# State-space loop: the skip term's scaling by D on ScalarE in place of GpSimd

## The chip, the cores and the metric

The kernel runs on one core of a Trainium2 chip. A core has five engines with queues of their own, which run side by side and wait for each other by semaphores: TensorE (PE, matrix products into PSUM; PEld is its weight load), VectorE (DVE), ScalarE (ACT), GpSimd (POOL) and SyncE (SP, DMA issue). The metric is the device time of one launch in microseconds (us). TensorE's clock is granted at one of two levels; the profile lists the granted share.

## What is computed

Six layers on a residual stream of 4 x 512 tokens of 256 values, with a layer norm in front of each: an expert layer, a state-space layer, the expert layer again, a second kind of expert layer, attention, and that expert layer again. The change is in the state-space layer, with 32 heads of 64 values in 8 groups and a state of 32 values a group:

```python
zxbcdt = (hidden_states @ W_in + b_in) * mup_vector
...
xBC = jnp.transpose(jax.nn.silu(conv + conv_b[None, :, None]), (0, 2, 1))
x = xBC[..., :D_SSM].reshape(Bb, Ll, H, P)
...
dt = jax.nn.softplus(dt + dt_bias)
a = jnp.exp(dt * -jnp.exp(A_log))
db = dt[..., None, None] * x[..., None] * Bh[:, :, :, None, :]
...
states = lax.associative_scan(combine, (a, db), axis=1)[1]
y = jnp.einsum('blhps,blhs->blhp', states, Ch) + D_param[None, None, :, None] * x
y = y.reshape(Bb, Ll, D_SSM) * jax.nn.silu(z)
yg = y.reshape(Bb, Ll, G, D_SSM // G)
var = jnp.mean(yg * yg, axis=-1, keepdims=True)
y = (yg * lax.rsqrt(var + EPS)).reshape(Bb, Ll, D_SSM) * norm_w
return y @ W_out + b_out
```

The term of the change is `D_param * x`, the skip term.

## The kernel before

`mamba` works group by group (four heads, 256 columns), in each group sequence by sequence (4), and in each sequence in four chunks of 128 tokens, chunks 0 to 3. One chunk of one group is a step; there are 8 x 4 x 4 = 128 steps. The order is written out by hand: `step(it, n)` stands once for each engine, and `rounds` runs it for 32 steps (two groups) a round: three rounds in a loop of the hardware, the fourth written out. The engines work on different steps at the same time, held together by counting semaphores.

In step n:

- PE makes the decays' products (`ps_decay`), the gate z and the scores (`ps_cbz`), and turns x and B of chunk n to token rows in one PSUM bank (`ps_x`, `tokens`). Then it transposes `y_gated` of chunk n-2 (`turn`, L2168), multiplies chunk n-1 (`mix`: decay mix times xdt, L2154; the state's products L2151 and L2160), projects chunk n-3 out, and, in three of four steps, projects a third of the next sequence's x, B and C (`ps_proj`).
- VectorE gates chunk n-2 (`y_gated`, L2294, from `y_sum` and z), runs one tap of the convolution of the next sequence, the scan that makes the decays (L2304), `xdt` = x times dt out of PSUM (L2307), and more taps (L2281; nine a sequence, spread 2, 3, 2, 2 over the chunks). Then `y` of chunk n-1 (L2320, L2324 or L2326), the state (L2331 to L2338), the residual (L2344) and the low part of the transposed y (L2349).
- ScalarE takes a projected third out of PSUM twice (`padded` L2215 and `conv` L2217, both with a scale and a bias of one word a partition), then z and cb, then, once `xdt` has read the bank, B (`b_tok`, L2249) and x (`x_tok`, L2250) of chunk n; then SiLU of the thirds whose taps are done (L2225; B and C apart in chunk 3, L2227 and L2228), the squares of `y_gated` n-2 (L2257) and the high part of its transpose (L2260).
- GpSimd multiplies `mix` = decays times scores (L2044), `x_skip` = x_tok times D (L2049), `xdt_decayed` (L2052), adds `y_sum` = y + x_skip of chunk n-1 (L2059), and makes rstd of chunk n-2 (L2064, L2067). In ten steps of each round it prepares weights too: two products of the next group's weights a step (`prepare`, L1700 to L1713), in steps 3 to 7 and 20 to 24 of the round.

`x_tok`, `x_skip`, `y` and most others have two buffers, used in turn. `wait_apart` waits on a semaphore in an instruction of its own. s_xs counts ScalarE's x, s_yd GpSimd's y_sum, s_xe GpSimd's xdt_decayed. The first taps of a sequence, in the step behind chunk 3, need conv of ScalarE, which needs the projection that PE makes last in chunk 3's step.

Of the kernel before, what the change touches and what calls it, by code (L numbers as in the profile page):

```python
# [14 lines left out]
ALU = mybir.AluOpType  # L15
ACT = mybir.ActivationFunctionType
AX = mybir.AxisListType.X
P = 128
# [48 lines left out]
def wait_apart(eng, sem, value, passed):  # L67

    eng.wait_ge(sem, value)
    eng.sem_inc(passed, 1)  # L70
# [1583 lines left out]
def mamba(nc, M, name, y_rows, w_in, b_in, conv_w, conv_b, a_log, d_param, dt_bias, norm_w, w_out, b_out, mup):  # L1654
# [5 lines left out]
    H, PD, G, S, KW = 32, 64, 8, 32, 4  # L1660
    DS = H * PD
    GF = DS // G
# [5 lines left out]
    with Stage(nc, name) as keep:  # L1668
# [268 lines left out]
        with Stage(nc, name + "m") as s:  # L1937
# [6 lines left out]
            lt = [s.sb(f"decay{j}", [P, HG, P]) for j in range(2)]  # L1944
            cb = [s.sb(f"cb{j}", [P, P]) for j in range(2)]
            mt = [s.sb(f"mix{j}", [P, HG, P]) for j in range(2)]
            xs, xdt, xde, xd, ys, yo, yd, yg = ([s.sb(f"{n}{j}", [P, HG, PD]) for j in range(2)] for n in
                                                ("x_tok", "xdt", "xdt_decayed", "x_skip", "y", "y_off", "y_sum", "y_gated"))
            zs = [s.sb(f"z{j}", [P, GF]) for j in range(4)]
            bt = [s.sb(f"b_tok{j}", [P, S]) for j in range(2)]  # L1950
            state = s.sb("state", [S, HG, PD])
# [34 lines left out]
            def heads_at(it, n):  # L1986

                return bass.ds(it * (2 * HG) + n // (NB * NC) * HG, HG)
# [36 lines left out]
            @block.gpsimd  # L2025
            def _(pool):
                pool.sem_inc(s_xe, 2)
                nc.gpsimd.memset(eps_c[:, :], EPS)
                nc.gpsimd.memset(half_c[:, :], -0.5)
                for j in range(2):  # L2030
# [7 lines left out]
                def step(it, n):  # L2038
                    if there(it, n):
                        slot, b, c = steps[n]  # L2040
                        j = n % 2
                        pool.wait_ge(s_scan, it * N + (n + 2))
                        pool.wait_ge(s_zs, it * N + (n + 2))
                        nc.gpsimd.tensor_tensor(mt[j][:, :, :], lt[j][:, :, :],  # L2044
                                                cb[j][:, :].unsqueeze(1).to_broadcast([P, HG, P]), ALU.mult)\
                            .then_inc(s_mt, 1)
                        wait_apart(pool, s_xs, it * N + (n + 2), s_pool_passed)
                        heads = heads_at(it, n)
                        nc.gpsimd.tensor_tensor(xd[j][:, :, :], xs[j][:, :, :],  # L2049
                                                dsk[:, heads].unsqueeze(2).to_broadcast([P, HG, PD]), ALU.mult)  # L2050
                        pool.wait_ge(s_xdt, it * N + (n + 2))
                        nc.gpsimd.tensor_tensor(xde[j][:, :, :], xdt[j][:, :, :],  # L2052
                                                lt[j][:, :, P - 1:P].to_broadcast([P, HG, PD]), ALU.mult)\
                            .then_inc(s_xe, 1)
                    if there(it, n - 1):
                        p = n - 1
                        pool.wait_ge(s_ys, it * N + (p + 2))
                        pool.wait_ge(s_xe, it * N + (p + 3))
                        nc.gpsimd.tensor_tensor(yd[p % 2][:, :, :], ys[p % 2][:, :, :], xd[p % 2][:, :, :], ALU.add)\  # L2059
                            .then_inc(s_yd, 1)  # L2060
                    if there(it, n - 2):
                        p = n - 2
                        pool.wait_ge(s_sq, it * N + (p + 1))
                        nc.gpsimd.tensor_tensor(ssq[p % 2][:, :], ssq[p % 2][:, :], eps_c[:, :], ALU.add)\  # L2064
                            .then_inc(s_eps, 1)
                        pool.wait_ge(s_eps, it * N + (p + 1))
                        nc.gpsimd.tensor_tensor(rstd[p % 2][:, :], ssq[p % 2][:, :], half_c[:, :], ALU.pow)\  # L2067
                            .then_inc(s_rs, 1)
                    if n in CARRY:
                        slot, a, e = CARRY[n]  # L2070
                        if a == 0:

                            pool.wait_ge(s_o, it * N + (1 if slot else N // 2 + 1))
                        k = 1 if slot else 2
                        prep(pool, slot, it * 2 + 1 if slot else it * 2 + 2, a, e,
                             it * (2 * PREP) + k * PREP, it * 2 + k)
# [127 lines left out]
            def _(act):  # L2204
# [32 lines left out]
                def step(it, n):  # L2237
                    if there(it, n):
                        slot, b, c = steps[n]
                        mm, j = n // NC, n % 2  # L2240
                        if c < UNITS:
# [5 lines left out]
                        act.wait_ge(s_xt, it * N + (n + 1))  # L2247
                        act.wait_ge(s_xdt, it * N + (n + 2))
                        nc.scalar.activation(bt[j][:, :], psX[:, GF:GF + S], ACT.Copy)  # L2249
                        nc.scalar.activation(xs[j][:, :, :], psX[:, 0:GF].rearrange("p (h d) -> p h d", h=HG),  # L2250
                                             ACT.Copy).then_inc(s_xs, 1)
                        if c > 0:
                            unit_out(it, mm + 1, c - 1)
                    if there(it, n - 2):
# [11 lines left out]
            def _(dve):  # L2266
# [22 lines left out]
                def step(it, n):  # L2289
                    if there(it, n - 2):  # L2290
                        p = n - 2
                        dve.wait_ge(s_yd, it * N + (p + 1))
                        dve.wait_ge(s_zs, it * N + (p + 2))
                        nc.vector.tensor_tensor(yg[p % 2][:, :, :], yd[p % 2][:, :, :],  # L2294
                                                zs[p % 4][:, :].rearrange("p (h d) -> p h d", h=HG), ALU.mult)\
                            .then_inc(s_yg, 1)
# [107 lines left out]
```

## Time and profile before

| | us |
|---|---|
| median of 3 runs | 3229.5 (3223.52 to 3233.16) |
| profiled execution, own time | 3228.97 |
| its span, first to last instruction | 3227.2 |
| of it up to the loop's first scan | 421.73 |
| first to last scan of the loop (128 steps) | 865.67 |
| from the last scan to the end | 1939.80 |

| in the 865.67 us of the loop | busy us |
|---|---|
| PE | 852.22 |
| weight loads (PEld) | 607.91 |
| VectorE | 777.01 |
| GpSimd | 676.45 |
| ScalarE | 425.90 |

The times of an instruction are its start and duration; an engine's next one often starts some 0.1 us before the last has ended. The ends of matrix products are modelled, so a busy PE says that PE had work, not that it ran at its peak. In brackets behind a row stands how long the engine had been idle before it, and who ended that. An idle time costs nothing unless its engine is the one that others wait for.

### The profile page before, as it was taken

What the parts mean: (1) busy time and instruction counts of PE and PEld (TensorE: products, weight loads), DVE (VectorE), ACT (ScalarE), POOL (GpSimd) and SP (SyncE); (2) the same over time, 40 slices, a digit from 0 to 9 for tenths busy, and PEclk for the clock granted to TensorE, in tenths of its full rate; (3) what the DMA queues carried; (4) which work ended last, traced back from release to release, by engine and by line L of the source; (5) the groups of instructions that cost most, each with busy time, mean ns of one, the idle gap of its engine ahead of it and who ended that gap; (6) DMA issues with size and microseconds to landing.
All of it is one profiled execution on the core that took longest, in us unless ns stands there. A gap on an engine that the chain in (4) does not pass through costs nothing. (4 is left out here: it accounts for less than half of the span.)

```text
span 3227.2 us, 46333 instructions
## 1 busy us (share of the span) xinstructions
PE 2842.0 (88%) x14360; PEld 1982.8 (61%) x14360; DVE 2060.5 (64%) x3606; ACT 1295.4 (40%) x2866; POOL 1479.0 (46%) x1568
## 2 busy tenths in 40 slices
PE   5996299999999999599759999978898985999998
PEld 2663167667677777266437888855444443788887
DVE  5223679889889989522265555565878875455554
ACT  2221245445445554222132222235888874222222
POOL 3332567777778878133222121114777773121210
PEclk7998689989999999699879999988999996999999
DMA  6113000000000000511211100000000001100000
GB/s 220 43 44 74 14 25 1 14 14 1 14 14 13 1 13 1 191 41 44 68 46 30 30 15 15 1 15 1 1 1 0 0 1 37 30 18 27 15 0 27
DMA packets 113044, 93.62 MB, mean 29 GB/s; under 512 B 58589, under 2 KB 100094, under 8 KB 112838
## 3 DMA queue, kind: packets, MB, share of 16 engines
q1 hardware_dynamic: 101126, 68.29, 7.2%
q0 software_dynamic: 7488, 18.63, 1.8%
q10 hardware_dynamic: 4224, 4.19, 0.4%
q8 instruction: 100, 1.64, 0.2%
q14 instruction: 106, 0.87, 0.1%
HBM read 76.39 MB, written 16.53 MB: 29 GB/s over the span
## 5 line engine op out<-in xcount | busy, mean ns | idle before, releaser
L1407 POOL TENSOR_TENSOR atm_probs_lo<-atm_probs,atm_probs_hi 128x512 fp32r<-128x512 f32 x256 | 330.8, 1307 | 114.4 <-ACT atm_probs_hi L1527 113.2
L534 ACT ACTIVATE f_e_h_hi<-f_e_h 128x512 fp32r<-128x512 f32 x192 | 121.4, 632 | 532.2 <-DVE f_e_h L626 532.2
L496 POOL TENSOR_TENSOR f_e_g_hi<-f_e_raw_g,zero 128x768 fp32r<-128x768 f32 x16 | 24.0, 1501 | 635.6 <-PE f4x_O L76 269.3
L2044 POOL TENSOR_TENSOR ssmm_mix<-ssmm_decay,ssmm_cb 128x512 f32<-128x512 f32 x128 | 187.4, 1464 | 193.8 <-DVE ssmm_decay L2304 192.3
L633 DVE TENSOR_TENSOR f_e_h_lo<-f_e_h,f_e_h_hi 128x512 fp32r<-128x512 f32 x192 | 159.0, 828 | 162.9 <-ACT f_e_h_hi L534 162.9
L2281 DVE SCALAR_TENSOR_TENSOR ssmm_conv<-ssmm_padded,ssm_conv_w_x,ssmm_conv 128x512 f32<-128x512 f32 x198 | 213.4, 1078 | 48.1 <-ACT ssmm_conv L2217 45.8
L1573 DVE TENSOR_REDUCE atm_row_max<-atm_S 128x1 f32<-128x512 f32 x256 | 170.9, 673 | 40.3 <-PE atm_S L1448 40.2
L1526 ACT ACTIVATE atm_probs<-atm_T 128x512 f32<-128x512 f32 x256 | 153.1, 598 | 82.5 <-PE atm_T L1467 81.6
L2304 DVE TENSOR_TENSOR_SCAN ssmm_decay<-ssmm_ps_decay,ssm_delta 128x512 f32<-128x512 f32 x128 | 155.0, 1211 | 0.0
L1527 ACT ACTIVATE atm_probs_hi<-atm_T 128x512 fp32r<-128x512 f32 x256 | 153.5, 600 | 0.0
L2154 PEld LDWEIGHTS ssmm_ps_y<-ssmm_xdt,ssmm_mix 128*128 128x128 f32 x1024 | 130.4, 200 | 33.2 <-issue 33.1
L2154 PE MATMUL ssmm_ps_y<-ssmm_xdt,ssmm_mix 128*128 128x64 f32 x1024 | 145.3, 287 | 0.0
L1467 PE MATMUL atm_T<-atm_q_shifted,atm_k_stack 64*128 64x512 f32 x256 | 132.5, 518 | 2.5 <-ACT atm_probs_hi L1527 2.4
L1448 PE MATMUL atm_S<-atm_k_stack,atm_q_stack 64*128 64x512 f32 x256 | 129.3, 508 | 1.3 <-DVE atm_row_max L1573 1.1
L623 DVE TENSOR_TENSOR f_e_silu<-f6x_U,f_e_silu 128x512 f32<-128x512 f32 x96 | 66.2, 690 | 98.1 <-PE f6x_U L76 98.1
L623 DVE TENSOR_TENSOR f_e_silu<-f4x_U,f_e_silu 128x512 f32<-128x512 f32 x96 | 66.3, 690 | 97.8 <-PE f4x_U L76 97.8
L2049 POOL TENSOR_TENSOR ssmm_x_skip<-ssmm_x_tok,ssm_d_skip 128x256 f32<-128x256 f32 x128 | 125.9, 983 | 0.0
L76 PE MATMUL f4x_O<-f_e_d_hi,f_e_h_hi 128*128 128x256 f32 x384 | 109.4, 285 | 9.2 <-DVE f_e_h_lo L633 9.2
L76 PE MATMUL f6x_O<-f_e_d_hi,f_e_h_hi 128*128 128x256 f32 x384 | 109.4, 285 | 9.1 <-DVE f_e_h_lo L633 9.1
L1478 PE MATMUL atm_C<-atm_probs_hi,atm_v_batch 128*64 128x512 f32 x256 | 113.2, 442 | 0.8 <-ACT atm_raw_ctx L1535 0.4
L2281 DVE SCALAR_TENSOR_TENSOR ssmm_conv<-ssmm_padded,ssm_conv_w_bc,ssmm_conv 64x512 f32<-64x512 f32 x99 | 109.2, 1103 | 2.3 <-ACT ssmm_conv L2217 2.2
L2249 ACT ACTIVATE ssmm_b_tok<-ssmm_ps_x 128x32 f32<-128x32 f32 x128 | 25.2, 197 | 210.0 <-DVE ssmm_xdt L2307 210.0
(679 smaller groups left out, 9139.3 us busy)
## 6 DMA issues: line engine op xcount, KB each, us to landing
f_w_g<-in_L_ffn_w_dram SPq DMA_DIRECT2D x16, 512.0 KB, 8.9
f_w_u<-in_L_ffn_w_dram SPq DMA_DIRECT2D x16, 512.0 KB, 9.7
f_w_d<-in_L_ffn_w_dram SPq DMA_DIRECT2D x16, 512.0 KB, 10.4
f_e_raw_g<-in_L_ffn_wg_dram SPq DMA_DIRECT2D x32, 192.0 KB, 2.6
f_e_raw_u<-in_L_ffn_wu_dram SPq DMA_DIRECT2D x32, 192.0 KB, 3.6
f_e_raw_d<-in_L_ffn_wd_dram SPq DMA_DIRECT2D x16, 384.0 KB, 4.3
ssmn_back<-f_y_rows SPq DMA_DIRECT2D x8, 512.0 KB, 5.7
f4n_back<-f_y_rows SPq DMA_DIRECT2D x8, 512.0 KB, 6.2
```

Source lines behind the costliest of these rows:

```text
L76: last = nc.tensor.matmul(out, lhs[a], rhs[b], start=start and n == 0, stop=stop and n == len(PASSES) - 1, **kw)
L623: nc.vector.tensor_tensor(sg[j][0:k, :], psU[j][0:k, :], sg[j][0:k, :], ALU.mult)\
L633: nc.vector.tensor_tensor(hr[j][1][0:k, :], hf[j][0:k, :], hr[j][0][0:k, :], ALU.subtract)\
L1407: nc.gpsimd.tensor_tensor(pr[j][1][:, :], pT[j][:, :], pr[j][0][:, :], ALU.subtract)\
L1467: nc.tensor.matmul(psT[u % 2][:, :], ks[n % 4][rows, t * P:(t + 1) * P], q2[n % 2][rows, :], start=True, stop=True).then_inc(s_st, 1)
L1526: nc.scalar.activation(pT[j][:, :], psT[u % 2][:, :], ACT.Exp, scale=HD ** -0.5)
L1527: nc.scalar.activation(pr[j][0][:, :], psT[u % 2][:, :], ACT.Exp, scale=HD ** -0.5).then_inc(s_exp, 1)
L1573: nc.vector.tensor_reduce(mx[n % 2][:, u:u + 1], psS[u % 2][:, :], AX, ALU.max).then_inc(s_mx, 1)
L2044: nc.gpsimd.tensor_tensor(mt[j][:, :, :], lt[j][:, :, :], cb[j][:, :].unsqueeze(1).to_broadcast([P, HG, P]), ALU.mult)\
L2154: last = nc.tensor.matmul(psY[:, h * PD:(h + 1) * PD], mt[j][:, h, :], xdt[j][:, h, :], start=True, stop=True)
L2281: nc.vector.scalar_tensor_tensor(acc[j][0:m, :], xr[j][0:m, t:t + L], w[:, col, t], acc[j][0:m, :], ALU.mult, ALU.add).then_inc(s_cv if k ...
L2304: nc.vector.tensor_tensor_scan(lt[j][:, :, :].rearrange("p h i -> p (h i)"), psA[:, :], delta[:, :], 0.0, ALU.mult, ALU.add).then_inc(s_sc ...
```

## The change

ScalarE no longer copies x as it is. It writes `x_skip` itself, head by head: four activations of 128x64 out of the same PSUM bank, each with that head's D as scale (one word a partition of `d_skip`). GpSimd's product and the buffers `x_tok` are gone. Since ScalarE now writes the buffer that GpSimd's y_sum reads, ScalarE waits for y_sum of two steps before (s_yd, which starts at 2 so that the first two steps pass; VectorE's wait on it is raised by 2 to match), and GpSimd waits for s_xs ahead of y_sum instead of behind mix.

```diff
-            xs, xdt, xde, xd, ys, yo, yd, yg = ([s.sb(f"{n}{j}", [P, HG, PD]) for j in range(2)] for n in
-                                                ("x_tok", "xdt", "xdt_decayed", "x_skip", "y", "y_off", "y_sum", "y_gated"))
+            xdt, xde, xd, ys, yo, yd, yg = ([s.sb(f"{n}{j}", [P, HG, PD]) for j in range(2)] for n in
+                                                ("xdt", "xdt_decayed", "x_skip", "y", "y_off", "y_sum", "y_gated"))
...
                 pool.sem_inc(s_xe, 2)
+                pool.sem_inc(s_yd, 2)
...
-                        wait_apart(pool, s_xs, it * N + (n + 2), s_pool_passed)
-                        heads = heads_at(it, n)
-                        nc.gpsimd.tensor_tensor(xd[j][:, :, :], xs[j][:, :, :],
-                                                dsk[:, heads].unsqueeze(2).to_broadcast([P, HG, PD]), ALU.mult)
...
                         pool.wait_ge(s_ys, it * N + (p + 2))
+                        pool.wait_ge(s_xs, it * N + (p + 2))
...
-                        nc.scalar.activation(xs[j][:, :, :], psX[:, 0:GF].rearrange("p (h d) -> p h d", h=HG),
-                                             ACT.Copy).then_inc(s_xs, 1)
+                        wait_apart(act, s_yd, it * N + (n + 1), s_act_passed)
+                        for h in range(HG):
+                            head = bass.ds(it * (2 * HG) + (n // (NB * NC) * HG + h), 1)
+                            last = nc.scalar.activation(xd[j][:, h, :], psX[:, h * PD:(h + 1) * PD], ACT.Copy,
+                                                        scale=dsk[:, head])
+                        last.then_inc(s_xs, 1)
...
-                        dve.wait_ge(s_yd, it * N + (p + 1))
+                        dve.wait_ge(s_yd, it * N + (p + 3))
```

On GpSimd, in a step in which weights are prepared (`ssm_w_z_hi` and `ssm_w_x_hi` are weights), this stands in a row before:

```order
L2044 TENSOR_TENSOR ssmm_mix<-ssmm_decay,ssmm_cb 128x512
L2049 TENSOR_TENSOR ssmm_x_skip<-ssmm_x_tok,ssm_d_skip 128x256
L2052 TENSOR_TENSOR ssmm_xdt_decayed<-ssmm_xdt,ssmm_decay 128x256
L2059 TENSOR_TENSOR ssmm_y_sum<-ssmm_y,ssmm_x_skip 128x256
L2063 REGISTER_ALU
L2064 TENSOR_TENSOR ssmm_mean_square<-ssmm_mean_square,ssmm_eps 128x1
L2067 TENSOR_TENSOR ssmm_rstd<-ssmm_mean_square,ssmm_minus_half 128x1
L1721 REGISTER_ALU
L1713 TENSOR_TENSOR ssm_w_z_hi<-ssm_raw_z,zero 128x512
L1713 TENSOR_TENSOR ssm_w_x_hi<-ssm_raw_x,zero 128x512
```

And in the changed kernel, in the same step:

```order
L2045 TENSOR_TENSOR ssmm_mix<-ssmm_decay,ssmm_cb 128x512
L2049 TENSOR_TENSOR ssmm_xdt_decayed<-ssmm_xdt,ssmm_decay 128x256
L2057 TENSOR_TENSOR ssmm_y_sum<-ssmm_y,ssmm_x_skip 128x256
L2061 REGISTER_ALU
L2062 TENSOR_TENSOR ssmm_mean_square<-ssmm_mean_square,ssmm_eps 128x1
L2065 TENSOR_TENSOR ssmm_rstd<-ssmm_mean_square,ssmm_minus_half 128x1
L1721 REGISTER_ALU
L1713 TENSOR_TENSOR ssm_w_z_hi<-ssm_raw_z,zero 128x512
L1713 TENSOR_TENSOR ssm_w_x_hi<-ssm_raw_x,zero 128x512
```

The product for x_skip is gone, and xdt_decayed and y_sum move up by one place.

On ScalarE, in the step of chunk 3, before:

```order
L2245 ACTIVATE ssmm_z<-ssmm_ps_cbz 128x256
L2246 ACTIVATE ssmm_cb<-ssmm_ps_cbz 128x128
L2248 REGISTER_ALU
L2249 ACTIVATE ssmm_b_tok<-ssmm_ps_x 128x32
L2250 ACTIVATE ssmm_x_tok<-ssmm_ps_x 128x256
L2227 ACTIVATE ssmm_bT<-ssmm_conv 32x512
L2228 ACTIVATE ssmm_cT<-ssmm_conv 32x512
L2257 ACTIVATE ssmm_squares,ssmm_mean_square<-ssmm_y_gated 128x256
L2260 ACTIVATE ssmm_yT_hi<-ssmm_ps_yT 128x256
L69 REGISTER_ALU
L2215 ACTIVATE ssmm_padded<-ssmm_ps_proj,ssm_bias_x,ssm_mup_x 128x512
L2217 ACTIVATE ssmm_conv<-ssmm_ps_proj,ssmm_tap_bias_x,ssmm_tap_scale_x 128x512
```

And in the changed kernel:

```order
L2243 ACTIVATE ssmm_z<-ssmm_ps_cbz 128x256
L2244 ACTIVATE ssmm_cb<-ssmm_ps_cbz 128x128
L2246 REGISTER_ALU
L2247 ACTIVATE ssmm_b_tok<-ssmm_ps_x 128x32
L2251 ACTIVATE ssmm_x_skip<-ssmm_ps_x,ssm_d_skip 128x64 x4
L2225 ACTIVATE ssmm_bT<-ssmm_conv 32x512
L2226 ACTIVATE ssmm_cT<-ssmm_conv 32x512
L2259 ACTIVATE ssmm_squares,ssmm_mean_square<-ssmm_y_gated 128x256
L2262 ACTIVATE ssmm_yT_hi<-ssmm_ps_yT 128x256
L69 REGISTER_ALU
L2213 ACTIVATE ssmm_padded<-ssmm_ps_proj,ssm_bias_x,ssm_mup_x 128x512
L2215 ACTIVATE ssmm_conv<-ssmm_ps_proj,ssmm_tap_bias_x,ssmm_tap_scale_x 128x512
```

Four activations stand where one stood, with all else of the step behind them in the same order.

## Rows read from the trace of the kernel before

**Rows 1.** Eleven quiet cycles, summed: length, then busy us of each engine.

```profile
sum 283.04, PE 283.04 PEld 203.46 DVE 266.29 ACT 148.64 POOL 208.41; mean PE 25.73 PEld 18.50 DVE 24.21 ACT 13.51 POOL 18.95
```

**Rows 2.** Sixteen cycles in or just behind a weights' preparation, summed, same view.

```profile
sum 445.35, PE 435.85 PEld 311.18 DVE 392.58 ACT 215.54 POOL 371.71; mean PE 27.24 PEld 19.45 DVE 24.54 ACT 13.47 POOL 23.23
```

**Rows 3.** Four cycles at the loop's edges, summed, same view.

```profile
sum 118.43, PE 114.49 PEld 79.78 DVE 99.69 ACT 52.72 POOL 81.28; mean PE 28.62 PEld 19.94 DVE 24.92 ACT 13.18 POOL 20.32
```

**Rows 4.** The cycles just behind a preparation; last three columns PEclk, DMA share, GB/s.

```profile
583.15:612.32 29.17, 28.42 (x157) 20.37 (x156) 24.19 (x42) 13.51 (x38) 21.03 (x27) 0.88 0.12 35
806.62:834.27 27.65, 27.14 (x158) 19.29 (x157) 24.22 (x43) 13.51 (x38) 19.94 (x26) 0.94 0.14 37
1026.77:1052.87 26.10, 25.38 (x157) 18.27 (x156) 24.14 (x42) 13.52 (x38) 21.16 (x27) 1.00 0.14 39
...
sum 108.88, PE 106.90 PEld 76.56 DVE 96.64 ACT 54.10 POOL 83.33; mean PE 26.73 PEld 19.14 DVE 24.16 ACT 13.52 POOL 20.83
```

**Rows 5.** Waits, 420 to 1297 us: waiting, releaser, total us, times, longest.

```profile
ACT ssmm_padded L2215 <- PE ssmm_ps_proj L76: 125.1, 92, 4.0
...
DVE ssmm_y_gated L2294 <- POOL ssmm_y_sum L2059: 34.3, 71, 1.6
...
PE ssmm_ps_yT L2168 <- DVE ssmm_y_gated L2294: 12.9, 18, 2.7
```

**Rows 6.** Timeline of PE: start, duration, instruction; a quiet and a prepared cycle.

```profile
744.36 0.33 PE L2168 MATMUL ssmm_ps_yT<-ident,ssmm_y_gated 128*128 128x128 f32 x1
...
467.37 0.44 PE L2168 MATMUL ssmm_ps_yT<-ident,ssmm_y_gated 128*128 128x128 f32 x2 [0.57 <-DVE ssmm_y_gated L2294]
```

**Rows 7.** Timeline of GpSimd in a quiet cycle, steps of chunks 2 and 3.

```profile
739.66 1.27 POOL L2044 TENSOR_TENSOR ssmm_mix<-ssmm_decay,ssmm_cb 128x512 f32<-128x512 f32 x1 [1.46 <-DVE ssmm_decay L2304]
740.89 1.06 POOL L2049 TENSOR_TENSOR ssmm_x_skip<-ssmm_x_tok,ssm_d_skip 128x256 f32<-128x256 f32 x1
...
748.19 0.79 POOL L2049 TENSOR_TENSOR ssmm_x_skip<-ssmm_x_tok,ssm_d_skip 128x256 f32<-128x256 f32 x1
```

**Rows 8.** Timeline of VectorE, the same two steps.

```profile
739.83 1.65 DVE L2281 SCALAR_TENSOR_TENSOR ssmm_conv<-ssmm_padded,ssm_conv_w_bc,ssmm_conv 64x512 f32<-64x512 f32 x1
...
742.18 0.62 DVE L2333 TENSOR_TENSOR ssmm_state<-ssmm_state,ssm_decay_of_chunk 32x256 f32<-32x256 f32 x1
...
743.90 0.40 DVE L2294 TENSOR_TENSOR ssmm_y_gated<-ssmm_y_sum,ssmm_z 128x256 f32<-128x256 f32 x1
...
746.34 0.73 DVE L2281 SCALAR_TENSOR_TENSOR ssmm_conv<-ssmm_padded,ssm_conv_w_bc,ssmm_conv 64x512 f32<-64x512 f32 x1
...
751.00 0.75 DVE L2281 SCALAR_TENSOR_TENSOR ssmm_conv<-ssmm_padded,ssm_conv_w_x,ssmm_conv 128x512 f32<-128x512 f32 x1 [0.30 <-ACT ssmm_conv L2217]
```

**Rows 9.** Timeline of ScalarE in the step of chunk 3.

```profile
746.45 0.20 ACT L2249 ACTIVATE ssmm_b_tok<-ssmm_ps_x 128x32 f32<-128x32 f32 x1 [2.02 <-DVE ssmm_xdt L2307]
746.54 0.38 ACT L2250 ACTIVATE ssmm_x_tok<-ssmm_ps_x 128x256 f32<-128x256 f32 x1
747.11 0.63 ACT L2227 ACTIVATE ssmm_bT<-ssmm_conv 32x512 f32<-32x512 f32 x1 [0.19 <-DVE ssmm_conv L2281]
...
749.45 0.78 ACT L2215 ACTIVATE ssmm_padded<-ssmm_ps_proj,ssm_bias_x,ssm_mup_x 128x512 f32<-128x512 f32 x1 [0.26 <-PE ssmm_ps_proj L76]
```

**Rows 10.** Timeline of GpSimd in a step with weights, chunk 1.

```profile
565.92 0.61 POOL L2049 TENSOR_TENSOR ssmm_x_skip<-ssmm_x_tok,ssm_d_skip 128x256 f32<-128x256 f32 x1
```

**Rows 11.** Timeline of VectorE around it: y_gated of two steps.

```profile
560.16 0.42 DVE L2294 TENSOR_TENSOR ssmm_y_gated<-ssmm_y_sum,ssmm_z 128x256 f32<-128x256 f32 x1 [0.26 <-POOL ssmm_y_sum L2059]
...
567.82 0.42 DVE L2294 TENSOR_TENSOR ssmm_y_gated<-ssmm_y_sum,ssmm_z 128x256 f32<-128x256 f32 x1 [1.64 <-POOL ssmm_y_sum L2059]
```

**Rows 12.** Timeline of ScalarE in the layer norm ahead of the loop.

```profile
336.28 0.58 ACT L235 ACTIVATE ssmn_xn<-x,ssmn_shift,ssmn_rstd 128x256 f32<-128x256 f32 x1
336.77 0.36 ACT L244 ACTIVATE xT_hi<-ssmn_T 128x256 fp32r<-128x256 f32 x1
337.04 0.58 ACT L235 ACTIVATE ssmn_xn<-x,ssmn_shift,ssmn_rstd 128x256 f32<-128x256 f32 x1
```

## The prediction

> **What bounds the kernel now.** The change touches only the state-space loop. I first cut it into cycles: four steps (chunks 0 to 3 of a sequence) from one scan on VectorE to the fourth after it. They fall into three kinds. Eleven quiet cycles take 283.04 us, 25.73 each, and PE is busy for every one of those 283.04 us [rows 1]. Sixteen cycles in or just behind the stretches in which GpSimd prepares the next group's weights take 445.35 us, 33.7 more than 16 × 25.73; PE is idle for 9.5 of them [rows 2]. Four cycles at the loop's edges (start, two back edges, exit) take 118.43 us, 15.5 too much [rows 3]. So in a quiet cycle PE is the bound, and work taken off GpSimd or VectorE there buys nothing. What can be won is the 33.7 us.
>
> Next the waits, to see what PE stands for. PE's transposes of y_gated wait 12.9 us for VectorE, 18 times, and VectorE's y_gated waits 34.3 us for GpSimd's y_sum, 71 times [rows 5]. PE transposes y_gated two steps after its chunk. In a quiet cycle the transpose in chunk 3's step starts at 744.36, 0.06 us behind the end of y_gated (743.90 + 0.40): there is no reserve [rows 6, 8]. When the preparation has pushed VectorE back, PE stands, 0.57 us at 467.37 [rows 6]. Such a stop often costs more than itself. The cycles at 583.15 and 1026.77 do the same work with nearly the same idle PE (0.75 and 0.72 us); one has a granted clock of 0.88 and lasts 29.17 us, the other 1.00 and 26.10 [rows 4]. Of TensorE's two levels, 2.4 and 1.2 GHz, part of the first ran at the lower, and that is 3.1 us.
>
> **GpSimd: one product fewer a step.** x_skip goes, 128 times, 0.6 to 1.06 us a piece [rows 7, 10]. These durations are not all work. VectorE's convolution tap at 739.83 takes 1.65 us where its twin at 746.34 takes 0.73 [rows 8]. The long one ends (741.48) 0.55 us behind GpSimd's mix (740.93), and x_skip, begun at 740.89, ends 0.47 behind the tap [rows 7, 8]. They take turns. (The Trainium skill, SBUF — State Buffer, section "Who interferes with whom", has a port pair that VectorE and GpSimd share under an exclusive lock, taken also by VectorE instructions with two SBUF inputs. By that rule the removal clears 0.5 us of lock a step; the trace agrees on the turns.)
>
> What comes back, by chunk. Chunk 2: xdt_decayed takes x_skip's place behind mix and ends about where x_skip does, 741.95, ahead of the state product at 742.18. That product takes 0.62 us for 256 columns, y_gated with as many 0.40 [rows 8]: **0.2 us** off VectorE's path. Chunk 0: y_gated waits 0.26 us for y_sum [rows 11]; y_sum would then follow y itself, and about **0.15** returns. Chunk 1: its second tap stands behind xdt_decayed instead of x_skip, at best **0.1** earlier. Chunk 3: y_sum comes 0.79 us earlier (x_skip at 748.19), but the tap behind y_gated waits for ACT's conv anyway, 0.30 [rows 7, 8]: reserve, no pace. Sum: VectorE gives PE chunk 3's y_gated about 0.45 us earlier. In a quiet cycle nobody needs it, **0 us**, because PE is full [rows 1].
>
> In the prepared cycles it is needed. Behind the weights' products GpSimd runs mix, x_skip (0.61 at 565.92), xdt_decayed and y_sum in one row, and y_gated starts at 567.82 after 1.64 us idle [rows 10, 11]. Without x_skip and with the 0.15 of the step before it starts some 0.75 us earlier, and a step later another 0.8 is gone. PE's stops are 0.72 us in the mean (12.9 / 18). Those in the first two cycles of a preparation should vanish, and the dropped clock with them. In the cycle after it [rows 4] VectorE must gain 0.7 on PE; it has the 0.45, and perhaps 0.3 from y_gated's wait in chunk 1 behind the last weights (34.3 / 71 is 0.48 in the mean). That is about even. The four such cycles take 108.88 us, 6.0 over 4 × 25.73; half stays: 3. For stops that only shrink elsewhere I leave 2.7 more, and of the loop's edges I count nothing. **33.7 − 3 − 2.7 = 28 us.**
>
> **ACT: four activations in place of one.** x_tok goes and four of 128x64 come, with a scale read from SBUF, 512 in place of 128. From start to start 32 columns without such a scale take 0.09 us (746.45 to 746.54) [rows 9] and 256 take 0.27 (336.77 to 337.04); 256 with a scale and a bias of one word a partition take 0.49 (336.28 to 336.77) [rows 12]. So 64 plain columns are 0.12, and one such operand adds at most half of 0.22: 0.23 each, 0.92 for four, **0.65 more** than now, and some 0.05 for one more wait. Bounds: 0.12 each, + 0.2 us in all; the whole 0.22 on each, 0.34 and + 1.1 us. I take the middle, since the new row differs from [rows 12] by one operand of two.
>
> The Trainium skill (ScalarE: Activation LUTs, "What ACT_TABLE_LOAD costs") speaks against the change: 186 ns fixed for an activation, 0.833 ns a column, 93 ns for each pointer operand, 93 ns of overlap back to back. By it one of the four is 0.24 us, an estimate, and the four 0.96: the sum would stay. No row shows this shape yet.
>
> What covers it: ACT is busy 148.64 of the eleven quiet cycles' 283.04 us [rows 1], and padded waits 1.36 us for PE in the mean (125.1 / 92) [rows 5]. Chunk 3 is the tight one. There bT starts at 747.11 after 0.19 idle, and all is back to back until padded (749.45), which waits 0.26 for PE [rows 9]. With + 0.7 bT starts at about 747.5, 0.4 later, and padded, conv and the tap move by 0.4 − 0.26 = **0.14 us**. Against VectorE's 0.45 that leaves 0.3 in hand: 0 us. Nobody else waits for the later x_skip: y_sum and PE's mix products use it a step later, and so do PE's next transposes into that PSUM bank.
>
> **The new waits.** ACT waits for y_sum of two steps before. VectorE's y_gated of that chunk waited for it already, and on VectorE it stands ahead of this step's scan and xdt, for which ACT waits anyway: 0 us. On GpSimd the wait for x_skip moves from behind mix to before y_sum. Were it late, y_sum, eps, rstd and the weights' products would queue behind it and y_gated wait; but ACT has written it a step, over 5 us, before. xdt_decayed comes earlier, and no wait in [rows 5] is for it.
>
> **Rivals.** (A) The stops shrink but the clock still drops, or new stops come where VectorE and GpSimd now take turns otherwise. For: the cycle at 806.62 has 0.51 us of idle PE and a clock of 0.94 [rows 4]. Then the idle 9.5 us and a few more return: 12 us, 3217. (B) Nothing moves: the prepared cycles are late by the weights' products against the taps, which stay, and elsewhere PE sets the pace. Against: x_skip stands on that row of work [rows 10]. 3229, ± 9.7. (C) **Slower, by ACT.** If each of the four costs 0.34 us, bT of chunk 3 moves by 0.9 and the tap by 0.63. VectorE gains 0.45 and had 0.06 in reserve [rows 6, 8]; from about + 0.5 us on this decides. Beyond it PE stands in every quiet cycle, 0.1 us × 11 = 1, the clock drops in half of them, 5 × 3.1 = 15, and the prepared cycles give nothing back: 3245.
>
> **How the numbers follow.** The profiled execution took 3228.97 us, 1.8 more than its span and 0.5 below the median of 3229.5. Forecast: 3228.97 − 28 = 3201. Chances: forecast 0.52, A 0.17, B 0.19, C 0.12. Low end: all 33.7 us and 4 of the loop's start, 3191, so 3190. High end: 3226 takes in A and that half of B that gains a little; C and the rest of B are left out. A measurement tells 0.3% (9.7 us) from no change: faster 0.69, same 0.19, slower 0.12.
>
> **What would show it.** Right: 512 x_skip rows on ACT, 0.23 us from start to start; quiet cycles still 25.6 to 25.9 us with PE full; y_gated's wait for y_sum far below 34 us; PE's waits for y_gated below 5 us; a clock of 1.00 in the prepared cycles, except perhaps the last. Wrong: the tap of chunk 3 waits 0.8 us or more for conv (C); as many dropped stretches behind shorter stops (A); the sixteen cycles still near 445 us (B).

## The result, and the profile after

The changed kernel takes 3189.4 us (median; 3189.15 to 3192.49), the kernel before 3227.4 beside it; the ratio is 0.9883, 95% interval 0.9866 to 0.9900. Timed once more (experiment 1) it was 0.9877, 0.9851 to 0.9902. Faster was right, and so was the place; the size was not: 38 us went where 28 were forecast, and 3189.4 lies 0.6 us below the low end of the range. That 0.6 us alone says little, since executions of one kernel differ by more; what was missed shows in the cycles.

The profiled execution took 3192.49 us (span 3190.7), 36.5 less than that of before. First to last scan of the loop went from 865.67 to 832.24 us. The busy time of the engines in the whole launch, from the page:

```profile
PE 2814.9 (88%) x14360; PEld 1965.5 (62%) x14360; DVE 2049.8 (64%) x3606; ACT 1365.6 (43%) x3250; POOL 1412.7 (44%) x1440
```

The stretches after, in the same cut as [rows 1 to 4]: the eleven quiet cycles, the sixteen in or just behind a preparation, the four edges, and of the sixteen the first just behind a preparation with the sum of all four such cycles. Columns: length, busy us of PE, PEld, VectorE, ScalarE, GpSimd; in single stretches then the granted clock, DMA share, GB/s.

```profile
sum 282.82, PE 282.82 PEld 203.41 DVE 263.68 ACT 172.38 POOL 182.92; mean PE 25.71 PEld 18.49 DVE 23.97 ACT 15.67 POOL 16.63
...
sum 413.82, PE 413.82 PEld 296.77 DVE 386.35 ACT 250.48 POOL 342.88; mean PE 25.86 PEld 18.55 DVE 24.15 ACT 15.65 POOL 21.43
...
sum 117.10, PE 112.88 PEld 78.70 DVE 98.16 ACT 61.80 POOL 71.05; mean PE 28.22 PEld 19.68 DVE 24.54 ACT 15.45 POOL 17.76
...
578.61:603.88 25.27, 25.27 (x157) 18.25 (x156) 23.81 (x43) 15.64 (x50) 19.05 (x23) 1.00 0.15 40
...
sum 100.94, PE 100.94 PEld 72.93 DVE 95.26 ACT 62.58 POOL 79.96; mean PE 25.23 PEld 18.23 DVE 23.81 ACT 15.64 POOL 19.99
```

The quiet cycles gave 0.2 us. The sixteen went from 445.35 to 413.82, 31.5 us less, and PE, idle for 9.5 us of them before, is not idle once. The edges gave 1.3, the short last cycle 0.35: together 33.4. The remaining 3.1 of the 36.5 us lie ahead of the loop's first scan (1.2) and behind its last (1.85), in code that the change does not touch.

The waits from 420 to 1270 us, 17 us past the last scan (waiting, releaser, total us, times, longest), beside [rows 5]:

```profile
ACT ssmm_padded L2213 <- PE ssmm_ps_proj L76: 69.9, 81, 4.4
...
POOL ssmm_y_sum L2057 <- DVE ssmm_y L2326: 30.6, 62, 4.4
POOL ssmm_y_sum L2057 <- DVE ssmm_y L2328: 19.2, 20, 1.0
DVE ssmm_y_gated L2296 <- POOL ssmm_y_sum L2057: 6.5, 7, 1.1
PE ssmm_ps_yT L2166 <- DVE ssmm_y_gated L2296: 4.4, 4, 1.9
```

y_gated waits 6.5 us for GpSimd instead of 34.3, and GpSimd's y_sum now waits 49.8 us for VectorE's y: of the two, GpSimd is no longer the late one. PE's wait for y_gated is 4 stops and 4.4 us where there were 18 and 12.9. None of the four lies in the sixteen cycles: one is at the loop's start, one behind the first back edge, and two at the end, where the last steps drain.

GpSimd, then VectorE, then PE in chunks 2 and 3 of a quiet cycle, beside [rows 6 to 8]:

```profile
726.12 1.26 POOL L2045 TENSOR_TENSOR ssmm_mix<-ssmm_decay,ssmm_cb 128x512 f32<-128x512 f32 x1 [0.80 <-DVE ssmm_decay L2306]
727.35 1.07 POOL L2049 TENSOR_TENSOR ssmm_xdt_decayed<-ssmm_xdt,ssmm_decay 128x256 f32<-128x256 f32 x1
728.81 0.84 POOL L2057 TENSOR_TENSOR ssmm_y_sum<-ssmm_y,ssmm_x_skip 128x256 f32<-128x256 f32 x1 [0.38 <-DVE ssmm_y L2326]
```

```profile
726.29 1.64 DVE L2283 SCALAR_TENSOR_TENSOR ssmm_conv<-ssmm_padded,ssm_conv_w_bc,ssmm_conv 64x512 f32<-64x512 f32 x1
...
728.64 0.40 DVE L2335 TENSOR_TENSOR ssmm_state<-ssmm_state,ssm_decay_of_chunk 32x256 f32<-32x256 f32 x1
...
730.14 0.40 DVE L2296 TENSOR_TENSOR ssmm_y_gated<-ssmm_y_sum,ssmm_z 128x256 f32<-128x256 f32 x1
...
737.56 0.75 DVE L2283 SCALAR_TENSOR_TENSOR ssmm_conv<-ssmm_padded,ssm_conv_w_x,ssmm_conv 128x512 f32<-128x512 f32 x1 [1.11 <-ACT ssmm_conv L2215]
```

```profile
730.93 0.44 PE L2166 MATMUL ssmm_ps_yT<-ident,ssmm_y_gated 128*128 128x128 f32 x2
```

xdt_decayed took x_skip's contended place (1.07 us; in the medians it went from 0.617 to 1.069), and the state product beside its end is down from 0.62 to 0.40. So the turn-taking was mostly handed on and not removed: in the quiet cycles GpSimd's busy time fell by 0.58 us a step (208.41 − 182.92 over 44 steps), where the product that went had a median of 1.06. y_gated ends at 730.54, 0.39 us ahead of PE's transpose, where the reserve was 0.06. ScalarE's step of chunk 3, beside [rows 9]:

```profile
732.69 0.20 ACT L2247 ACTIVATE ssmm_b_tok<-ssmm_ps_x 128x32 f32<-128x32 f32 x1 [1.65 <-DVE ssmm_xdt L2309]
732.80 0.93 ACT L2251 ACTIVATE ssmm_x_skip<-ssmm_ps_x,ssm_d_skip 128x64 f32<-128x64 f32 x4
733.60 0.61 ACT L2225 ACTIVATE ssmm_bT<-ssmm_conv 32x512 f32<-32x512 f32 x1
...
736.01 0.78 ACT L2213 ACTIVATE ssmm_padded<-ssmm_ps_proj,ssm_bias_x,ssm_mup_x 128x512 f32<-128x512 f32 x1 [0.34 <-PE ssmm_ps_proj L76]
```

The four take 0.80 us from the first to bT, 0.20 each (the median of one is 0.315 from start to end). padded still waits 0.34 us for PE behind them.

### The profile page after: what moved, and what is told of

Its sections match the earlier page's. It is cut to its first block and busy times, and to the rows that moved or that the text cites. A ratio compares the mean times of both kernels' runs of the same rounds, so it can differ in the third digit from the quotient of the medians.

```text
span 3190.7 us, 46617 instructions
## 1 busy us (share of the span) xinstructions
PE 2814.9 (88%) x14360; PEld 1965.5 (62%) x14360; DVE 2049.8 (64%) x3606; ACT 1365.6 (43%) x3250; POOL 1412.7 (44%) x1440
## 5 line engine op out<-in xcount | busy, mean ns | idle before, releaser
L2049 POOL TENSOR_TENSOR ssmm_xdt_decayed<-ssmm_xdt,ssmm_decay 128x256 f32<-128x256 f32 x128 | 126.0, 984 | 0.0
L2057 POOL TENSOR_TENSOR ssmm_y_sum<-ssmm_y,ssmm_x_skip 128x256 f32<-128x256 f32 x128 | 97.4, 761 | 49.8 <-DVE ssmm_y L2326 30.6
L2251 ACT ACTIVATE ssmm_x_skip<-ssmm_ps_x,ssm_d_skip 128x64 f32<-128x64 f32 x512 | 119.1, 315 | 0.2 <-issue 0.2
```

## The experiments

Twelve runs: the changed kernel once more, ten of variants of it (one variant was run twice), and one of a variant of the kernel before. "Loop" is first to last scan of the profiled execution; "sixteen" and "edges" are the sums of the same cycles as above. Each ratio is of medians, to the kernel before, timed beside it; loop, sixteen and edges are of one execution each. The two need not agree to a few us: in the fourteen profiled executions what follows the last scan, which no edit touches, took 1925.8 to 1941.5 us.

| run | ratio, 95% interval | loop, us | sixteen | edges |
|---|---|---|---|---|
| before | 1 | 865.7 | 445.4 | 118.4 |
| the change | 0.9883 (0.9866 to 0.9900) | 832.2 | 413.8 | 117.1 |
| 1, the change again | 0.9877 (0.9851 to 0.9902) | 828.7 | 413.9 | 113.6 |
| 2, product in all steps | 0.9997 (0.9979 to 1.0014) | 868.6 | 449.5 | 117.1 |
| 3, in the preparing steps | 0.9931 (0.9906 to 0.9957) | 861.3 | 441.8 | 118.2 |
| 4, in the other steps | 0.9935 (0.9911 to 0.9958) | 850.3 | 429.9 | 118.4 |
| 5, product behind rstd | 0.9966 (0.9954 to 0.9978) | 855.5 | 435.0 | 119.2 |
| 6, a fill behind mix | 0.9930 (0.9905 to 0.9955) | 840.1 | 419.8 | 119.0 |
| 7, one plain copy on ScalarE | 0.9873 (0.9842 to 0.9905) | 836.7 | 417.9 | 117.5 |
| 8, six activations | 0.9878 (0.9853 to 0.9904) | 830.8 | 415.6 | 114.1 |
| 9, eight activations | 0.9970 (0.9952 to 0.9988) | 850.1 | 426.5 | 117.8 |
| 10, rounds written out | 0.9857 (0.9830 to 0.9885) | 824.1 | 417.1 | 104.7 |
| 11, the same again | 0.9824 (0.9798 to 0.9850) | 825.1 | 416.6 | 106.2 |
| 12, before, written out | 0.9971 (0.9955 to 0.9987) | 869.0 | 457.6 | 108.6 |

**1. The change again**, with no edit.

> The changed kernel as it is, timed once more beside the kernel before, so that the ratios of all variants stand against one of many runs. Theory (the whole excess of the prepared cycles went, the prediction only withheld terms that did not stay): a ratio of 0.988 to 0.989 again and a loop of 832 us, first to last scan. Rival (part of the 38 us was the spread of single executions, and the forecast's 28 us is the true size): a ratio near 0.991.

The ratio is the same, so the 38 us are no accident of one timing; the sixteen cycles agree to 0.1 us between the two profiles. The loop is 3.5 us shorter, all of it in the cycles at the edges: 1.9 at the start, 2.8 at the first back edge, and 1.2 the other way at the second. PE's stops at the first back edge, in the first profile and in this one:

```profile
647.05 0.65 PE L2114 MATMUL ssmm_ps_decay<-ssm_decay_parts,ssm_select_head 96*128 96x128 bf16 x4 [1.27 <-issue]
650.33 0.48 PE L2166 MATMUL ssmm_ps_yT<-ident,ssmm_y_gated 128*128 128x128 f32 x2 [0.56 <-DVE ssmm_y_gated L2296]
```

```profile
646.52 0.65 PE L2114 MATMUL ssmm_ps_decay<-ssm_decay_parts,ssm_select_head 96*128 96x128 bf16 x4 [1.31 <-issue]
649.41 0.44 PE L2166 MATMUL ssmm_ps_yT<-ident,ssmm_y_gated 128*128 128x128 f32 x2 [0.17 <-DVE ssmm_y_gated L2296]
```

And the cycle that they lie in, with that of the second back edge (columns as above):

```profile
629.50:660.96 31.46, 29.62 (x160) 20.87 (x160) 25.50 (x42) 15.94 (x50) 18.55 (x22) 0.89 0.01 2
841.58:872.79 31.21, 29.54 (x160) 20.83 (x160) 25.52 (x42) 15.93 (x50) 18.55 (x22) 0.89 0.01 2
```

```profile
628.93:657.55 28.62, 27.09 (x162) 19.06 (x162) 24.88 (x43) 15.72 (x50) 17.63 (x22) 1.00 0.01 3
837.92:870.29 32.37, 30.72 (x159) 21.44 (x160) 25.50 (x42) 15.87 (x50) 18.52 (x22) 0.84 0.01 2
```

At the first, the stop for y_gated is 0.39 us shorter and the cycle 2.84: the clock was not lowered behind it. At the second, PE is idle for the same time (1.67 and 1.65 us), and the cycle is 1.16 us longer at a lower mean clock. So what an edge costs differs from one execution to the next, by up to 3 us with no edit at all.

**2 to 4. The product given back to GpSimd**, on data that nobody uses, while ScalarE does the scaling: first in every step, then only in the ten steps of a round that prepare weights (the line `if n in CARRY`), then only in the other 22 (`if n not in CARRY`).

```diff
+            spare_in = s.sb("spare_in", [P, HG, PD])
+            spare = [s.sb(f"spare{j}", [P, HG, PD]) for j in range(2)]
...
+                        if n in CARRY:
+                            nc.gpsimd.tensor_tensor(spare[j][:, :, :], spare_in[:, :, :],
+                                                    dsk[:, heads_at(it, n)].unsqueeze(2).to_broadcast([P, HG, PD]), ALU.mult)
```

In every step:

> The changed kernel with a product of the old shape (128x256, a constant tile times D) put back on GpSimd behind mix, its result not used; all of ScalarE's new work stays. If the product on GpSimd is the whole cause, the time returns to that of the kernel before, 3220 to 3230 us (3189 + 38, less what the waits on the old x_tok cost), the loop to about 866 us, and PE waits for y_gated 15 to 20 times again. If the gain came from the other halves of the change (x_skip ready a step earlier, the wait for it moved), it stays near 3190.

In the preparing steps:

> The same unused product, but only in the ten steps of each 32 in which GpSimd prepares weights. If the gain lies in the prepared cycles, most of the 38 us is lost: 3212 to 3228. If every product costs alike, 10/32 of it: 3201.

In the others:

> The same unused product in the other 22 steps of each 32 alone. If only the prepared cycles pay, the quiet cycles stay at 25.6 to 25.8 us and only the cycles behind a preparation, which have no reserve (0.06 us), come back: 3190 to 3202. If every product costs alike, 22/32: 3215.

With the product back in all steps nothing of the gain is left: 0.9997, the loop at 868.6 us, and the waits of before are back:

```profile
DVE ssmm_y_gated L2301 <- POOL ssmm_y_sum L2062: 29.7, 69, 1.6
...
PE ssmm_ps_yT L2171 <- DVE ssmm_y_gated L2301: 10.8, 19, 1.1
```

So the gain comes from GpSimd having one product less. The new waits and ScalarE's part are all in this run, and they account for nothing that can be told: the interval leaves room for some 7 us of the 38 (0.9979). The sums of the sixteen cycles and of the four just behind a preparation, with the product in every step, in the preparing steps, and in the others:

```profile
sum 449.53, PE 440.45 PEld 314.64 DVE 394.29 ACT 250.93 POOL 370.94; mean PE 27.53 PEld 19.67 DVE 24.64 ACT 15.68 POOL 23.18
...
sum 107.43, PE 106.47 PEld 75.89 DVE 96.93 ACT 62.64 POOL 81.00; mean PE 26.62 PEld 18.97 DVE 24.23 ACT 15.66 POOL 20.25
```

```profile
sum 441.76, PE 434.79 PEld 310.62 DVE 393.75 ACT 251.33 POOL 356.83; mean PE 27.17 PEld 19.41 DVE 24.61 ACT 15.71 POOL 22.30
...
sum 103.51, PE 103.51 PEld 73.94 DVE 94.77 ACT 62.58 POOL 76.09; mean PE 25.88 PEld 18.49 DVE 23.69 ACT 15.64 POOL 19.02
```

```profile
sum 429.90, PE 426.01 PEld 304.53 DVE 387.05 ACT 249.77 POOL 355.40; mean PE 26.63 PEld 19.03 DVE 24.19 ACT 15.61 POOL 22.21
...
sum 109.57, PE 107.03 PEld 76.92 DVE 96.67 ACT 62.47 POOL 82.56; mean PE 26.76 PEld 19.23 DVE 24.17 ACT 15.62 POOL 20.64
```

In these executions the ten steps of a round cost 28 us in the sixteen cycles, the other 22 cost 16, and all together 36. The medians weigh them otherwise: against 0.9883 the ten steps lose some 16 us, the other 22 some 17, and all together 37. So both parts matter, and whether they add up or overlap is not settled. That the 22 steps would lose so much was not expected (3190 to 3202 us, measured 3207.35). All of their 16 us lie in the second of each pair of cycles among the sixteen, 8.6 of them in the four of [rows 4], 109.57 against 100.94 us. There VectorE must catch up, and with the product in the row it does not. In the quiet cycles the product costs nothing where it stands in them (283.05 and 283.20 us against 282.82).

**5. The product behind rstd**, off the row that y_gated waits for, in every step.

```diff
+                    if there(it, n):
+                        nc.gpsimd.tensor_tensor(spare[j][:, :, :], spare_in[:, :, :],
+                                                dsk[:, heads_at(it, n)].unsqueeze(2).to_broadcast([P, HG, PD]), ALU.mult)
```

> The unused product behind rstd, the last place of the step, instead of behind mix. If only the place ahead of y_sum costs, 3188 to 3195. If GpSimd's load in the prepared steps costs, wherever it stands, since there the weights' products follow rstd and the next mix follows them, 3205 to 3228.

Against the change the loop loses 23 us instead of 36, and the launch, by the ratios, some 27 instead of 37. So some 27 to 36% of the product's price goes when it moves from in front of y_sum to behind rstd. Most of it stays, for behind rstd come the weights' products and the next mix, and with them the next y_sum. The move also changes what VectorE runs beside the product, so this run does not tell its place from its neighbours. GpSimd in such a step:

```profile
569.11 0.64 POOL L2068 TENSOR_TENSOR ssmm_rstd<-ssmm_mean_square,ssmm_minus_half 128x1 f32<-128x1 f32 x1
569.72 0.76 POOL L2071 TENSOR_TENSOR ssmm_spare<-ssmm_spare_in,ssm_d_skip 128x256 f32<-128x256 f32 x1
570.44 1.03 POOL L1713 TENSOR_TENSOR ssm_w_z_hi<-ssm_raw_z,zero 128x512 fp32r<-128x512 f32 x1
...
572.97 1.46 POOL L2048 TENSOR_TENSOR ssmm_mix<-ssmm_decay,ssmm_cb 128x512 f32<-128x512 f32 x1
```

**6. A fill in the product's place**, which reads nothing.

```diff
+                        nc.gpsimd.memset(spare[j][:, :, :], 1.0)
```

> The changed kernel with a fill of 128x256 on GpSimd behind mix instead of the product: GpSimd is held up by about the length of a fill, but reads nothing. If it is the turn-taking with VectorE's taps that costs, 3188 to 3195. If it is the place in GpSimd's row ahead of y_sum, and a fill is about as long as the product (0.6 us), 3210 to 3228; a shorter fill scales that down.

The fill is 0.31 us long where the product is 0.6 to 1.06:

```profile
L2051 POOL MEMSET ssmm_spare<- x128: 303/312/322, 423.4 to 1264.1; 128x256 f32 x128
```

The loop loses 8 to 11 us, and the launch, by the ratios, some 15. Three cycles with a preparation take 28.17 to 28.20 us at a clock of 0.94 in place of 26.64, and GpSimd is busy in the first of them for 24.86 us in place of 23.48, 1.38 more, about the length of the four fills in it. In the quiet cycles GpSimd's busy time does not grow (182.98 us against 182.92): there xdt_decayed behind the fill is shorter (median 0.82 in place of 1.07). So something is paid for length without reads, in the preparing steps. Since the fill is both shorter than the product and free of reads, this run does not tell how much of the product's price was turn-taking with VectorE and how much plain length.

**7. One plain copy on ScalarE**: the factor D is left out.

```diff
-                        for h in range(HG):
-                            head = bass.ds(it * (2 * HG) + (n // (NB * NC) * HG + h), 1)
-                            last = nc.scalar.activation(xd[j][:, h, :], psX[:, h * PD:(h + 1) * PD], ACT.Copy,
-                                                        scale=dsk[:, head])
-                        last.then_inc(s_xs, 1)
+                        nc.scalar.activation(xd[j][:, :, :], psX[:, 0:GF].rearrange("p (h d) -> p h d", h=HG),
+                                             ACT.Copy).then_inc(s_xs, 1)
```

> The changed kernel with one plain copy of 128x256 on ScalarE in place of the four scaled ones; the factor D is left out. The four took 0.197 us each from start to start against 0.263 for the one, so 0.52 us of ScalarE a step go. If they are hidden, 3187 to 3191 as now. If ScalarE holds the tap of chunk 3 up (the tap waits 1.1 us for conv there), up to 0.3 us in each of 32 cycles, 3180.

0.9873 against 0.9883 and 0.9877: the four activations cost nothing that can be measured (its one profiled loop, 836.7 us, is even longer than with the four). padded then waits longer for the same event, and the tap behind it as long as with the change (1.15 against 1.11):

```profile
736.77 0.78 ACT L2213 ACTIVATE ssmm_padded<-ssmm_ps_proj,ssm_bias_x,ssm_mup_x 128x512 f32<-128x512 f32 x1 [0.55 <-PE ssmm_ps_proj L76]
```

**8 and 9. Six and eight activations**, the first two or four into a tile that nobody reads.

```diff
+            spare = [s.sb(f"spare{j}", [P, HG, PD]) for j in range(2)]
...
+                        for h in range(4):
+                            head = bass.ds(it * (2 * HG) + (n // (NB * NC) * HG + h), 1)
+                            nc.scalar.activation(spare[j][:, h, :], psX[:, h * PD:(h + 1) * PD], ACT.Copy,
+                                                 scale=dsk[:, head])
```

Eight:

> Eight scaled activations instead of four on ScalarE, the first four into an unused tile: 0.79 us more of ScalarE a step. In the step of chunk 3 padded waits 0.34 us for PE, so it comes 0.45 late and takes the tap and VectorE's next cycle with it; the transposes of chunk 3 have 0.38 us in reserve in a quiet cycle and 0.06 behind a preparation. So quiet cycles grow by under 0.1 us, and the cycles behind a preparation stand 0.4 us, some with a dropped clock: 3193 to 3210. If ScalarE is far from the path, 3189; if each added 0.79 us counted in chunk 3, 3189 + 25 = 3214 or more.

Six:

> Six scaled activations a step on ScalarE instead of four; the first two go into an unused tile. Eight gave a ratio of 0.9970 and a loop of 850 us, four 0.9883 and 832 us. Theory (ScalarE's row has about 0.3 to 0.5 us to spare in chunk 3's step, beyond which each further 0.1 us stops TensorE and drops the clock): two more are 0.4 us, so the loop is between the two and nearer to four, 833 to 840 us, ratio 0.989 to 0.991. Rival (there is no spare time on ScalarE, the four activations already cost their share and every further one costs evenly): the loop at 841 us, half of the 18 us, ratio 0.993.

Six are free: 0.9878, less than the 0.989 to 0.991 that was expected. In chunk 3 padded now follows yT_hi with no wait for PE, so the reserve of a quiet cycle is used, and hardly exceeded:

```profile
735.75 0.78 ACT L2214 ACTIVATE ssmm_padded<-ssmm_ps_proj,ssm_bias_x,ssm_mup_x 128x512 f32<-128x512 f32 x1
```
With eight, what rival C described is there. The sum of the eleven quiet cycles, and PE in one of them:

```profile
sum 287.25, PE 286.15 PEld 205.09 DVE 264.13 ACT 201.76 POOL 182.72; mean PE 26.01 PEld 18.64 DVE 24.01 ACT 18.34 POOL 16.61
```

```profile
736.31 0.44 PE L2167 MATMUL ssmm_ps_yT<-ident,ssmm_y_gated 128*128 128x128 f32 x2 [0.18 <-DVE ssmm_y_gated L2301]
```

PE stands 14 times for y_gated, and the loop loses 18 to 21 us, 4.4 of them in the quiet cycles and 12.7 in the sixteen; by the ratios the launch loses some 28. That is more than the 3193 to 3210 us that were expected (3218.25). In an undisturbed quiet cycle the tap starts 25.29 us into it (526.23 − 500.94) where it was 24.94 with the change (737.56 − 712.62), and VectorE stands for ScalarE's yT_hi as well, 0.89 us in chunk 3's step. Against a plain copy ScalarE's point lies beyond 0.53 + 0.4 = + 0.9 us and before + 1.3.

**10 and 11. The rounds written out**: in the changed kernel the hardware loop of three rounds becomes three copies of the code.

```diff
-                with eng.Fori(0, LAST) as it:
+                for it in range(LAST):
```

> The changed kernel with all four rounds written out, no loop of the hardware. The two back edges cost PE 1.4 to 1.8 us of standing and 3.3 to 4.0 us in the step behind, 10.6 in sum. If the jump and what follows it is the cause, 3179 to 3183. If straight code must be fetched as the loop's is after a jump, or four times as much code costs more, 3190 or above.

And again:

> The changed kernel with all four rounds written out, timed once more in more rounds, since its first interval (0.9830 to 0.9885) overlaps that of the changed kernel with its hardware loop (0.9851 to 0.9902 in the second timing). Theory (the two back edges cost some 9 to 12 us together, and they go): first to last scan about 824 us, the three cycles behind an edge 26.0 us each, and a ratio of 0.984 to 0.986. Rival (the lower time of the first run was the spread of what lies outside the loop): the loop within 3 us of 829, and a ratio of 0.987 or more.

The cycles behind a back edge, 28.6 to 32.4 us with the loop in the two profiles of the change, take 26.00:

```profile
629.98:655.98 26.00, 26.00 (x160) 18.56 (x159) 24.22 (x43) 15.68 (x50) 18.20 (x22) 1.00 0.00 1
838.46:864.46 26.00, 26.00 (x160) 18.57 (x159) 24.22 (x43) 15.66 (x50) 18.21 (x22) 1.00 0.01 2
```

This is the fastest version: 3174.2 and 3176.8 us, 0.9824 and 0.9857 of before. The second interval (0.9798 to 0.9850) ends where that of the change in experiment 1 begins (0.9851); the first overlaps it. The traces bear it out with 4 to 8 us of the loop; what of the launch's further gain is its own and what is spread outside the loop is open.

**12. The kernel before, written out**, with the same edit.

> The kernel before, with all four rounds written out and no hardware loop. With the changed kernel the written-out rounds gave 0.9857 in place of 0.9883, some 13 us against what the change alone gave. Theory (each back edge costs a stop of TensorE of 1.4 to 1.9 us and a stretch at the lower clock, whatever stands in the steps): the loop becomes 8 to 13 us shorter than 866, about 855, ratio 0.996 to 0.9975, and the prepared cycles keep their stops at the transposes of y_gated, so the two gains add up. Rival (the back edges' cost is partly hidden behind the late VectorE of the kernel before): at most 4 us, ratio 0.999 or 1.

The ratio is in the range of the first theory, but the loop says otherwise. The edges are 9.9 us shorter, and the sixteen cycles 12.3 longer: the loop is 869.0, not 855. Three of the sixteen, and their sum:

```profile
664.56:697.60 33.04, 32.47 (x155) 23.09 (x156) 27.78 (x42) 13.63 (x38) 27.47 (x33) 0.74 0.06 17
...
884.08:910.73 26.65, 25.43 (x157) 18.27 (x158) 25.20 (x42) 13.31 (x38) 26.02 (x32) 1.00 0.00 1
...
1212.69:1244.61 31.92, 31.85 (x160) 22.41 (x159) 26.08 (x42) 13.53 (x38) 26.77 (x32) 0.79 0.00 1
...
sum 457.61, PE 451.09 PEld 321.64 DVE 402.86 ACT 216.28 POOL 375.15; mean PE 28.19 PEld 20.10 DVE 25.18 ACT 13.52 POOL 23.45
```

The first has one stop of 0.57 us. In stretches of 4 us behind it:

```profile
676.00:680.00 4.00, 3.43 (x16) 2.56 (x15) 3.62 (x6) 1.33 (x6) 3.92 (x7) 0.75 0.00 0
680.00:684.00 4.00, 4.00 (x17) 2.69 (x16) 3.80 (x9) 0.76 (x4) 3.92 (x7) 0.50 0.01 2
684.00:688.00 4.00, 4.00 (x13) 2.25 (x12) 4.00 (x4) 1.02 (x4) 3.92 (x4) 0.50 0.00 0
688.00:692.00 4.00, 4.00 (x16) 2.99 (x16) 2.10 (x4) 2.04 (x5) 2.34 (x4) 0.50 0.00 0
```

The clock stays at its lower level for over 12 us, and the cycle is 33.04 us long. So in this execution the gain at the edges was lost again to dropped clocks in the prepared cycles, whose stops the change takes away. The launches do not show that: the median of twelve was 0.3% below before, some 9 us, as much as the edges gave. This trace cannot decide between the two, for its loop is one execution's, and what follows the loop took 1925.8 us in place of 1939.8 in code that both share. Whether the two gains add up stays open.

## Why the prediction fell short

- **What bounds it, and where the gain is to be had: right.** Quiet cycles 282.82 us against 283.04, PE full; the gain is in the sixteen.
- **GpSimd's product, chunk by chunk: right in kind, a little high.** Chunk 2's state product lost 0.22 us (0.2 predicted). y_gated ends 0.39 ahead of PE's transpose in chunk 3's step, 0.33 more than before (0.45 predicted). Behind the weights' products y_gated starts 11.86 us into its cycle (563.83 − 551.97), not 12.55 (567.82 − 555.27): 0.69 earlier, 0.75 predicted; one step later it is 1.24 us, where 1.55 were predicted. PE's transpose follows that y_gated by 0.07 us, without a stop. The 0.5 us a step that the prediction took to be cleared of turn-taking were not: xdt_decayed took them over, and on VectorE only the state product's 0.22 us a cycle came back.
- **"Half stays: 3" and "2.7 more": the step that failed.** These two terms, 5.7 us held back from the 33.7 for stops and dropped clocks that would stay, had no row behind their size. No stop stayed: PE is not idle once in the sixteen cycles, and the clock is 1.00 in all of them. Of the 33.7 us above 16 × 25.73, 2.1 are left (413.82), so 31.5 went in place of 28. By term: the four cycles just behind a preparation fell by 7.9 us (108.88 to 100.94) where 3 were counted, which is 5.0 more; the other twelve keep 4.1 above 12 × 25.73 where 2.7 were held back, which is 1.4 less. Those 4.1 are no stops. The cycles are cut at VectorE's scans; one with a preparation comes out long (26.64, 162 matrix products in it) and the next short (25.27, 157), while PE works through. The mean stop of 0.72 us that the prediction measured its reserve against also held one of 2.7 us behind the last scan; without it the mean is 0.60 (10.2 / 17).
- **Edges at 0: 1.3 us too low in this execution**, 1.9 with the last cycle and the quiet ones. The edges of the same kernel gave 3.5 us more in the next profile, so this is within their spread.
- **The range's low end.** 3190 took the loop's 33.7 + 4 us from one execution and left nothing for what lies outside the loop, nor for the spread from one execution to the next. The profiled execution gained 36.5 us and, at 3192.49, lay within it; the median is 3.1 below that execution. From forecast to median it is 11.6 us: 3.5 in the sixteen cycles, 1.9 in the others, 3.1 outside the loop, 3.1 from the profiled execution to the median. The last two are spread: executions of the same changed kernel took 3181.39 to 3196.18 us in the second timing. An end some 6 us lower would have been due for them alone. With it the time would have lain in the range, and the median of the second timing, 3193.8 (beside 3231.55 for before), does so as it is; the size of the gain in the sixteen cycles was missed all the same.
- **ScalarE: right that it is hidden, the price too high.** 0.20 us each against 0.23, and with 0.27 for the plain copy of 256 columns [rows 12] + 0.53 for four against + 0.65. The estimate from the Trainium skill (ScalarE: Activation LUTs, "What ACT_TABLE_LOAD costs") was 0.24 from start to start; the trace has 0.20. For one alone, an estimated 186 + 53 + 93 = 332 ns by the page, the trace is near it with 315.
- **The sign named for rival C misled.** "The tap of chunk 3 waits 0.8 us or more for conv" came true, 1.11, and C did not. The tap waits longer because VectorE comes to it earlier; ScalarE's conv is where PE's projection lets it be (padded waits 0.34), and with a single plain copy the tap waits 1.15. A better sign is padded's own wait for PE: 0.34 us with the change and none with six activations, which were still free. It tells that the reserve is used up; with eight PE stops.
- **Rivals A and B** did not come: PE stops 4 times for y_gated, and the clock is 1.00 in the four cycles of [rows 4]. The clock is 1.00 in the other twelve too. C exists. Its "+ 0.5 us" is a shift of the tap: in the prediction's own working + 0.7 in ScalarE's row, wait included, moves the tap by 0.14, so the tap moves 0.5 at about + 1.0 of activations, and the runs have the point between + 0.9 and + 1.3. Its price for the quiet cycles was 1 us of stops and 15 of dropped clock; with eight activations they lost 4.4 in all.

## What to carry to other kernels

Cut the time between two like events into cycles, and add up the excess of the late ones over the quiet ones: it gave the place of the gain and its size within 2 us, while the discounts taken off it were guesses. Where an engine just misses a deadline of the bounding engine, taking one instruction from in front of it can remove all of the misses and the clock drops behind them, and giving it as much work later in the same step costs most of that again. Deduct from such a sum only what a row gives the size of. A longer wait of a follower is no sign that the one it waits for became slower; look at what that one waits for.

## What the runs showed of the hardware that was not expected

- **The price of a stop of PE does not follow its length.** 0.57 us was followed by over 12 us at the lower clock, a cycle 33.04 us long; the cycle from 1212.69 lasted 31.92 us at a clock of 0.79 with 0.07 us of idle PE; that from 884.08 has 1.22 us of idle PE and a clock of 1.00. In the changed kernel, stops of 1.67 and 1.65 us at the second back edge, in two executions, stand in cycles of 31.21 and 32.37 us.
- **A back edge of the hardware loop stops PE** for 1.27 to 1.67 us with no releaser in the profile; with what follows it, it costs 2.6 to 6.4 us (28.62 to 32.37 against 26.00). Written out, both are gone.
- **A GpSimd fill of 128x256 takes 0.31 us**, and with 128 of them that nobody waits for the loop was 8 to 11 us longer.
